# A new step order on all four engines of a graph and LSTM layer stack

### What is the reference?

```python
h = relu(layernorm(x)); x = x + L0(h)   # two adjacency products, three sigmoid gates, relu
h = relu(layernorm(x)); x = x + L1(h)   # diag, upper, lower part of adj, each with its own W
h = relu(layernorm(x)); x = x + L2(h)
h = relu(layernorm(x)); x = x + L3(h)   # Wh = h W; softmax over j of masked leaky_relu(s1_i + s2_j); attention @ Wh

def L2(h):
    h = relu(adj @ (h @ Wg0 + bg0)); h = relu(adj @ (h @ Wg1 + bg1))
    for p in (1, 2, 3, 4):              # window length
        wins = h[:, :nw * p].reshape(B * nw, p, 128)       # nw = 128 // p
        for t in range(p):              # c, hh start at zero
            i, f, g, o = split(wins[:, t] @ Wih[p-1].T + hh @ Whh[p-1].T + bias)
            c = sigmoid(f) * c + sigmoid(i) * tanh(g); hh = sigmoid(o) * tanh(c)
        h[:, p-1 : nw*p : p] = hh
    return h
```

### What was edited?

The numbers of PLAN are new for all four engines, and so the order of the steps in each engine's list. No step, tile, wait or instruction is added or taken out. The diff is cut to the start of the TensorE and VectorE lists and to their last stages; the lists of ScalarE and GpSimd, and the other stages, are renumbered in the same way.

```diff
 PLAN = {
     "pe": {
         "const": {
-            "warm1": (1350,), "warm0": (4259,), "colsum": (6400,),
+            "warm1": (1557,), "warm0": (5873,), "colsum": (8529,),
...
         },
         "pair": {
-            "3.0xig": (84147, 94634), "3.0xfo": (85072, 96683), "3.1xig": (86392, 97146), "3.1xfo": (87318, 98071),
-            "3.1rig": (88243, 99066), "3.1rfo": (89366, 100190), "3.2xig": (90687, 102712), "3.2xfo": (91810, 103637),
-            "3.2rig": (93511, 104562), "3.2rfo": (95559, 105686),
+            "3.0xig": (84663, 92007), "3.0xfo": (86445, 92925), "3.1xig": (86904, 96669), "3.1xfo": (87822, 97587),
+            "3.1rig": (88740, 98505), "3.1rfo": (89872, 99637), "3.2xig": (91089, 100854), "3.2xfo": (93384, 102480),
+            "3.2rig": (94405, 103992), "3.2rfo": (95537, 105124),
         },
         "last": {
-            "4.0xig": (107697, 101314, 111399, 112834), "4.0xfo": (108405, 102022, 112144, 113815),
-            "4.1rig": (119473, 106809, 114505, 118585), "4.1rfo": (119917, 107253, 114949, 119029),
-            "4.2xig": (123993, 109095, 116281, 120801), "4.2xfo": (127150, 109803, 116989, 121953),
-            "4.2rig": (127858, 110511, 117697, 122661), "4.2rfo": (128301, 110955, 118141, 123549),
-            "4.3rig": (131554, 115393, 121509, 126262), "4.3rfo": (131998, 115837, 123105, 126706),
+            "4.0xig": (107152, 101772, 111144, 112446), "4.0xfo": (108679, 103398, 111852, 113154),
+            "4.1rig": (120909, 106256, 113784, 117888), "4.1rfo": (121357, 106704, 114232, 118772),
+            "4.2xig": (123409, 107971, 115576, 119220), "4.2xfo": (124553, 109273, 116284, 121805),
+            "4.2rig": (125261, 110248, 116992, 122513), "4.2rfo": (125709, 110696, 117440, 122961),
+            "4.3rig": (129636, 114680, 120013, 126157), "4.3rfo": (130084, 115128, 120461, 126605),
         },
         "att": {
-            "h": (135204, 120361, 125822, 129882), "hT01": (140640, 128746, 133532, 135644),
-            "hT23": (141415, 128966, 134270, 136595), "wh01": (141699, 130322, 134760, 137970),
-            "wh23": (142356, 130765, 135864, 138414), "z": (142866, 132442, 136880, 139194),
-            "aT01": (147619, 138858, 144400, 144914), "aT23": (148206, 140284, 145134, 145501),
-            "num01": (148560, 140860, 145785, 146229), "num23": (149147, 143956, 146726, 147170),
+            "h": (133645, 118336, 124117, 129200), "hT01": (139217, 127053, 130532, 134621),
+            "hT23": (139833, 127271, 132068, 135929), "wh01": (140212, 128137, 132447, 136147),
+            "wh23": (141108, 128585, 133197, 136911), "z": (141556, 130750, 134839, 138127),
+            "aT01": (145880, 136595, 142646, 143323), "aT23": (146464, 137397, 142864, 144182),
+            "num01": (146746, 137679, 143605, 144464), "num23": (147320, 140660, 144912, 145360),
         },
     },
...
     "dve": {
         "const": {
-            "half": (750,), "warm": (751,), "identr": (1634,), "fst": (3760,), "fag": (4265,), "fve": (4514,),
-            "ebH": (6400,), "in0": (6603,), "ebL": (6739,), "colsum": (8235,), "rsL": (8671,), "in1": (8875,),
-            "a_in": (9197,), "out0": (9401,), "out1": (10314,), "a_out": (10635,), "biasH": (17999,),
-            "biasL": (20410,), "W3H": (20615,), "bgH": (28971,), "bgL": (34086,), "gb": (37194,), "gbO": (37398,),
-            "gbIF": (40117,), "W4H": (53999,), "w1": (57214,), "w2": (62223,), "maskr": (70834,), "w2r": (96278,),
-            "w2b": (101453,), "w1r": (114435,),
+            "half": (877,), "warm": (878,), "identr": (1614,), "fst": (3195,), "fag": (3694,), "fve": (3943,),
+            "ebH": (6346,), "in0": (6553,), "ebL": (6685,), "colsum": (8953,), "rsL": (9291,), "in1": (9492,),
+            "a_in": (9816,), "out0": (10019,), "out1": (10272,), "a_out": (11887,), "biasH": (22416,),
+            "biasL": (24842,), "W3H": (25044,), "bgH": (32529,), "bgL": (32781,), "gb": (50470,), "gbO": (51337,),
+            "gbIF": (51421,), "W4H": (51500,), "w1": (68715,), "w2": (95118,), "maskr": (96177,), "w2r": (98406,),
+            "w2b": (104335,), "w1r": (126441,),
...
         },
         "att": {
-            "x3": (135893, 121214, 126480, 130524), "st3": (136618, 122026, 127292, 131336),
-            "ag3": (137511, 123290, 128798, 132229), "ve3": (137892, 123671, 129179, 132610),
-            "ee": (144158, 133734, 138172, 140486), "lr": (144882, 134691, 138897, 141210),
-            "n0": (145490, 135299, 139504, 141892), "nm": (146603, 136501, 141818, 142603),
-            "r01": (149217, 142678, 146677, 147390), "out01": (149411, 142872, 146871, 147584),
-            "r23": (149930, 144765, 147467, 148103), "out23": (150124, 146084, 148180, 148699),
+            "x3": (134443, 119066, 124754, 129837), "st3": (135166, 119871, 125685, 130560),
+            "ag3": (136043, 122027, 126632, 131519), "ve3": (136424, 122494, 127302, 131986),
+            "ee": (142916, 132343, 136578, 139487), "lr": (143641, 133250, 137303, 140212),
+            "n0": (144245, 133854, 137907, 140816), "nm": (144955, 135045, 139199, 142108),
+            "r01": (147394, 138496, 144834, 145537), "out01": (147587, 138689, 145027, 145730),
+            "r23": (148097, 141405, 145609, 146240), "out23": (148290, 141598, 146312, 146822),
         },
     },
...
```

More of the change, by code:

```diff
@@ L107 @@
         "const": {
-            "warm1": (1350,), "warm0": (4259,), "colsum": (6400,),
+            "warm1": (1557,), "warm0": (5873,), "colsum": (8529,),
         },
         "front": {
[L111 to L116, removed]
+            "outb": (8753, 12006, 15982, 19958), "inb": (9217, 12470, 16446, 21280),
+            "hT": (9725, 12934, 16910, 21744), "in": (10252, 14228, 18204, 22180),
+            "gates": (11110, 15086, 19062, 25469), "out": (13370, 17346, 20422, 31680),
+            "z0": (23038, 29285, 35458, 48123), "z1": (23593, 29804, 35977, 48642),
+            "z2": (24431, 30642, 36815, 50057), "z3": (24950, 31161, 37334, 50576),
+            "sem": (26365, 32538, 38749, 52487),
         },
         "gcn": {
-            "q": (37257, 41043, 48620, 61495), "w0": (41931, 42866, 54865, 63787), "w1": (43826, 44760, 57204, 65784),
-            "w2": (45741, 46676, 59496, 68790),
+            "q": (37853, 41669, 49161, 61619), "w0": (42565, 43493, 56103, 64261), "w1": (44421, 45317, 58423, 66947),
+            "w2": (46331, 47227, 60723, 69259),
         },
         "lstm": {
[5 rows of a table removed]
[5 rows of a table added]
         },
         "pair": {
-            "3.0xig": (84147, 94634), "3.0xfo": (85072, 96683), "3.1xig": (86392, 97146), "3.1xfo": (87318, 98071),
-            "3.1rig": (88243, 99066), "3.1rfo": (89366, 100190), "3.2xig": (90687, 102712), "3.2xfo": (91810, 103637),
-            "3.2rig": (93511, 104562), "3.2rfo": (95559, 105686),
+            "3.0xig": (84663, 92007), "3.0xfo": (86445, 92925), "3.1xig": (86904, 96669), "3.1xfo": (87822, 97587),
+            "3.1rig": (88740, 98505), "3.1rfo": (89872, 99637), "3.2xig": (91089, 100854), "3.2xfo": (93384, 102480),
+            "3.2rig": (94405, 103992), "3.2rfo": (95537, 105124),
         },
         "last": {
[5 rows of a table removed]
[5 rows of a table added]
         },
         "att": {
[5 rows of a table removed]
[5 rows of a table added]
         },
@@ L150 @@
         "const": {
-            "fh0": (7300,), "semH": (15953,), "Wg0H": (33235,), "W2H": (40604,), "W1H": (41137,),
+            "fh0": (801,), "semH": (13911,), "Wg0H": (28355,), "W2H": (37081,), "W1H": (38438,),
         },
         "front": {
[6 rows of a table removed]
[6 rows of a table added]
         },
         "gcn": {
-            "qH": (38347, 42133, 53255, 62585), "y0": (43068, 44028, 56003, 64924),
-            "hin": (52758, 48759, 60872, 70398),
+            "qH": (40901, 42765, 51680, 62823), "y0": (43695, 44623, 57394, 65391),
+            "hin": (49242, 50109, 61819, 70355),
         },
         "lstm": {
[7 rows of a table removed]
[7 rows of a table added]
         },
         "pair": {
[4 rows of a table removed]
[4 rows of a table added]
         },
         "last": {
[10 rows of a table removed]
[10 rows of a table added]
         },
         "att": {
[5 rows of a table removed]
[5 rows of a table added]
         },
@@ L201 @@
         "const": {
-            "half": (750,), "warm": (751,), "identr": (1634,), "fst": (3760,), "fag": (4265,), "fve": (4514,),
-            "ebH": (6400,), "in0": (6603,), "ebL": (6739,), "colsum": (8235,), "rsL": (8671,), "in1": (8875,),
-            "a_in": (9197,), "out0": (9401,), "out1": (10314,), "a_out": (10635,), "biasH": (17999,),
-            "biasL": (20410,), "W3H": (20615,), "bgH": (28971,), "bgL": (34086,), "gb": (37194,), "gbO": (37398,),
-            "gbIF": (40117,), "W4H": (53999,), "w1": (57214,), "w2": (62223,), "maskr": (70834,), "w2r": (96278,),
-            "w2b": (101453,), "w1r": (114435,),
```

(28 more changed lines are left out.)

### What does the profiler show before the change?

One profiled execution on the slowest core, in us unless ns is written; L12 is line 12 of the kernel. 1 busy time (PEld: TensorE's weight loads), 2 busy tenths in 40 slices (PEclk: granted clock), 3 DMA queues, 4 the chain that ended last, 5 costly groups with the idle time before them and its releaser, 6 DMA issues.

```text
span 157.0 us, 2879 instructions; the slowest of 8 cores (156.1 to 157.0 us)
## 1 busy us (share of the span) xinstructions
PE 147.8 (94%) x929; PEld 123.0 (78%) x929; DVE 124.1 (79%) x431; ACT 121.0 (77%) x321; POOL 30.2 (19%) x54
## 2 busy tenths in 40 slices
PE   6979999999999999999999998999999978989991
PEld 2446767978989998789899976978999978767671
DVE  4587999999675179668788689697897889998793
ACT  3247899988869747969994883955779799999970
POOL 2633263051594035000000000000000031403000
PEclk9999999999999999999999999999999999999997
DMA  3779600000000000000000000000000000000125
GB/s 100 198 173 272 237 17 0 2 0 0 6 0 0 0 4 2 0 0 0 4 0 0 0 2 0 4 0 2 0 0 4 0 0 0 4 0 2 33 71 165
DMA packets 7183, 5.12 MB, mean 33 GB/s; under 512 B 768, under 2 KB 6144, under 8 KB 7168
## 3 DMA queue, kind: packets, MB, share of 16 engines
q1 hardware_dynamic: 7168, 4.94, 11.3%
HBM read 3.89 MB, written 1.05 MB: 31 GB/s over the span
## 4 chain that ended last, share of the span: by engine, by line
PE 61%; DVE 16%; ACT 14%; POOL 3%; issue 3%; DVEq 0%; POOLq 0%; ACTq 0%
PE bank L1103 15%; PE bank L1097 7%; ACT h L846 7%; PE bank L1089 7%; PE bank L1091 7%; PE bank L991 4%; PE bank L1056 3%; PE bank L1045 3%; PE bank L983 2%; DVE xin L833 2%; POOL rs L494 2%; PE bank L1214 2%; PE bank L1220 2%; PE bank L1083 2%; PE bank L1078 2%
## 5 line engine op out<-in xcount | busy, mean ns | idle before, releaser
L907 ACT ACTIVATE z<-bank,gb 128x128 f32<-128x128 f32 (+3 forms) x102 | 42.4, 464 | 10.0 <-PE bank L1103 8.3
L1103 PE MATMUL bank<-e,WhhT 128*128 128x128 f32 (+2 forms) x160 | 29.9, 332 | 0.6 <-DVE e L774 0.5
L1103 PEld LDWEIGHTS bank<-e,WhhT 128*128 128x128 f32 x160 | 23.1, 191 | 4.0 <-DVE e L774 1.1
L494 POOL TENSOR_TENSOR rs<-ve,half 128x4 f32<-128x4 f32 (+1 forms) x17 | 17.4, 1025 | 43.4 <-DVE ve L576 38.4
L1089 PE MATMUL bank<-hH,WihH 128*128 128x256 f32 (+2 forms) x72 | 22.1, 325 | 0.0
L846 ACT ACTIVATE h<-x,nb,rs 128x128 f32<-128x128 f32 x48 | 20.2, 488 | 1.3 <-POOL nb L498 1.2
L1091 PE MATMUL bank<-hH,WihL 128*128 128x256 f32 (+2 forms) x72 | 20.5, 300 | 0.0
L1097 PE MATMUL bank<-hL,WihH 128*128 128x256 f32 (+2 forms) x72 | 17.4, 305 | 0.1
L1089 PEld LDWEIGHTS bank<-hH,WihH 128*128 128x128 f32 x72 | 13.6, 189 | 0.8 <-issue 0.2
L1091 PEld LDWEIGHTS bank<-hH,WihL 128*128 128x128 f32 x72 | 13.6, 190 | 0.6
L1097 PEld LDWEIGHTS bank<-hL,WihH 128*128 128x128 f32 x72 | 11.6, 189 | 1.4 <-DVE hL L737 0.5
(11 more groups left out here) (143 smaller groups left out, 339.3 us busy)
## 6 DMA issues: line engine op xcount, KB each, us to landing
xin<-in_x SPq DMA_DIRECT2D x8, 128.0 KB, 4.8
WihT<-in_wih_t SPq DMA_DIRECT2D x1, 1024.0 KB, 11.9
out<-xin SPq DMA_DIRECT2D x8, 128.0 KB, 1.9
WhhT<-in_whh_t SPq DMA_DIRECT2D x1, 768.0 KB, 11.8
rows_bc<-in_rows SPq DMA_DIRECT2D x1, 320.0 KB, 7.4
mats<-in_sem_gcn_w SPq DMA_DIRECT2D x1, 320.0 KB, 9.1
graph_t<-in_graph SPq DMA_DIRECT2D x1, 256.0 KB, 4.4
attW<-in_att_w SPq DMA_DIRECT2D x1, 64.0 KB, 9.3
```

Source lines behind the costliest of these rows:

```text
L494: return g.tensor_tensor(rs[c][:, of], ve[c][:, 0, of], half[:, of], ALU.pow)
L907: return a(dst, src, ACT.Tanh, bias=gb[:, p - 1, which:which + 1], scale=(1.0 if which == G else 0.5) * (1.0 if p == 1 else 0.5))
L1103: ins = mm_(dst, weights[:, which * P:(which + 1) * P], x_, start=False, stop=True, skip_group_check=True)
```

### How long did it take before?

| | us |
|---|---|
| median of 3 runs | 159.01 (158.98 to 159.12) |
| the profiled execution, its span on the slowest core | 157.0 |
| spans of the 8 cores | 156.1 to 157.0 |
| TensorE busy | 147.8 (94%) |
| VectorE busy | 124.1 (79%) |
| ScalarE busy | 121.0 (77%) |
| GpSimd busy | 30.2 (19%) |
| TensorE on the chain that ended last | 61% |

### Faster or slower?

Change in run time: -0.65%.

The kernel with the new order takes 158.35 us (median of 20 runs), the kernel before, run beside it, 159.20 us: ratio 0.9935, 95% interval 0.9918 to 0.9952, that is 1.0 us off (0.8 to 1.3). The two intervals overlap at 1.1 to 1.3 us off.

The account below looks back on a forecast made before the run. The prediction took TensorE to bound the kernel nearly everywhere, so only gaps could shrink: 0.4 + 0.5 + 0.4 = 1.3 us off 159.01, giving 157.7 us, range 156.6 to 159.1 us.

Parts of the forecast that it names:

- First step: Windows of 3: input products of pair 1 fill TensorE's 0.51 us wait before 3.2rig of pair 0; 0.4 us back.
- Second step: Last LSTM stage into attention: chain 2's 0.87 us wait goes, chain 3's 0.43 us stays; net 0.5 us.
- growth of 0.4 us that was allowed: Before chain 3's transposes: the 0.43 us wait stays and may grow by 0.4, with four short steps instead of five.
- Third step: Final softmax of chain 0: chain 1's 0.52 us VectorE output step leaves its place between n0 and nm; 0.4 us.
- Fourth: Start keeps its first TensorE steps and late column-sum remainder; saturated front and GCN stages exchange equals; nothing counted.
- the pair stage: The windows of 3, where the forecast counted 0.4 us back from the 0.51 us gap.
- The feared way to the other side: Stretches without gaps: activations of about half a microsecond delay ones TensorE wants; three waits cost 1.6 us; slower chance 0.15.

Follow-up runs that it names:

- a second set of 6: The changed kernel with no further edit, run again for its profile against the kernel before: 157.22 us against 159.09, ratio 0.9901 (0.9870 to 0.9932).

### Why was the prediction right on the whole, and where it was wrong?

The forecast was that only gaps of TensorE could be filled, 1.3 us in all, to 157.7 us. Measured were 1.0 us off in 20 runs (ratio 0.9935, 0.9918 to 0.9952) and 1.6 us (1.1 to 2.1) in a second set of 6, so direction and size are right. The size is so in part by luck: of the three gains that were counted one did not come, and one that was not counted did.

**The main cause** is that TensorE gets through the same instructions sooner in three stretches. By the starts of its instructions, over the 8 cores, it needs 0.52 us less from the first z0 product to the windows of 3, 0.79 us less through the windows of 3, and 0.59 us less from there to the last transposes of hidden states. The view by stretch, before and after by turns (from:to, length, then busy us of TensorE's matmuls and of its weight loads, instructions in brackets), shows the first two of these stretches, with as many instructions before as after:

```profile
23.87:87.28 63.41, 62.79 (x420) 56.57 (x419) 48.41 (x155) 51.39 (x116) 15.13 (x19) 1.00 0.00 1
24.37:87.24 62.87, 62.29 (x420) 56.18 (x419) 48.89 (x151) 52.08 (x118) 15.04 (x19) 1.00 0.00 1
87.28:110.24 22.96, 22.45 (x116) 18.37 (x115) 17.78 (x37) 16.00 (x38) 0.00 (x0) 1.00 0.01 1
87.24:109.41 22.17, 22.17 (x116) 18.41 (x115) 18.45 (x39) 15.64 (x37) 0.00 (x0) 1.00 0.01 1
```

In the windows of 3 the weight loads stand idle for 3.76 instead of 4.59 us, which is the whole gain: there it is waiting that went. In the stretch ahead they stand idle for 6.69 instead of 6.84 us, and most of the 0.5 us lies within the times of the instructions themselves.

That was also taken apart on the chip. With the new order only from the end of the front to the end of the windows of 2, the first stretch was 0.42 us shorter and all stretches behind it as before. With it only in the first part of the windows of 3, that stretch was 0.63 us shorter. With it only behind the middle of the windows of 3, the stretch to the last transposes was 0.58 us shorter. Each of these three kernels alone is within its interval of no change (ratios 0.9986, 0.9986, 0.9984), so their size rests on the traces, one profiled execution of 8 cores for each; the new order up to the middle of the windows of 3 as a whole is clear in the run times too (ratio 0.9944, 0.9924 to 0.9964).

**First step, a 0.51 us gap before 3.2rig of pair 0, counted as 0.4 us: right mechanism, half its size.** The stretch gained 0.79 us, and 0.63 with this part alone changed. The 0.51 us was read from the matmul rows. The weight loads of the same instructions show 0.79 us there and another 0.22 us one step ahead, and both are gone after. The Trainium skill (Perfetto Trace Analysis, Tensor Engine Instruction) says that the end time of a TensorE instruction is estimated by the profiler and not observed. This case fits that: 0.28 us of the weight load's wait lay under matmuls that were drawn as running, and the stretch gained more than the 0.51 us that the matmul rows showed.

**Second step, the passage from the last LSTM stage to attention, counted as 0.5 us: right for the two waits that were named.** The 0.87 us wait before the transposes of chain 2 is gone. The 0.43 us wait of chain 3 became one of 0.54 us two steps earlier, before the wh products of chain 1, within the growth of 0.4 us that was allowed. Net 0.59 us, and one step more (wh23 of chain 2, about 0.5 us of TensorE time) was done before the point that ends the stretch, where it stood behind it in the kernel before. Part of this is owed to where the stretch ends. A third wait of the kernel before lies just ahead of that point and is gone:

```profile
137.72 0.44 PE L983 MATMUL bank<-ident,h 128*128 128x128 f32 x2 [0.40 <-ACT h L846]
```

After, a wait of the same kind, 0.55 us, stands just behind the point and counts in the next stretch. From the windows of 3 to the last product the two stretches together gave 0.63 us, where 0.9 us was counted.

**Third step, the softmax of chain 0 at the end, counted as 0.4 us: wrong.** The output step of chain 1 did leave its place between n0 and nm. In the chain of waits after, n0 and nm are almost adjacent (start, length, engine, tile, line):

```profile
148.45 0.60 DVE n L818
149.05 0.08 DVE rc L828
149.12 0.13 DVE nm L821
149.28 1.29 ACT z L969 x4
```

From z of chain 0 to its last product TensorE took 0.47 us less. But from h to z of chain 0 it took 0.43 us more, though wh23 of chain 2 was already done. num23 of chain 1 (0.45 us) now stands ahead of z, and TensorE waits 0.55 us in this stretch for ScalarE's normed input of chain 3. The stretch from h to the last product is 14.08 us against 14.12. With the tail's order alone changed it was 14.27 us and the kernel 159.25 us against 159.09. The step that failed is that a VectorE step taken off the chain shortens it. Its work has to be released earlier by a TensorE step, which then stands ahead of the chain's own.

**Fourth, that the start and the front, GCN and short LSTM stages exchange equals, because TensorE is busy there for 61.38 of 62.00 us: wrong twice, with opposite signs.** The start costs more. From the first transposes to the first z0 the starts give 13.70 us before and 14.08 after, and 14.08 in the other kernel that has the new start, 13.7 in the four that have the old one. TensorE waits there for ScalarE's copy of the transposes of chain 2:

```profile
20.69 1.03 PE L1013 MATMUL bank<-gate_t,e 128*128 128x3 f32 x8 [0.59 <-ACT e L884]
```

Two things meet in this wait. A pair of edge-bias products of chain 3, which stood between the transposes and the gates of chain 2, now comes behind, so nothing fills the wait. And the copy itself starts 9.66 us behind the first transposes instead of 9.22. On ScalarE it stands behind a step for chain 1 (18.91 us instead of 18.37 on the profiled cores), which waits for VectorE, and VectorE is late since a step of chain 0 (the first line is before, the other two are after):

```profile
15.17 1.14 DVE L708 SCALAR_TENSOR_TENSOR u<-h,gg,u 128x128 f32<-128x128 f32 x4 [0.59 <-ACT u L880]
...
14.96 1.88 DVE L708 SCALAR_TENSOR_TENSOR u<-h,gg,u 128x128 f32<-128x128 f32 x4
...
15.33 1.11 POOL L536 TENSOR_TENSOR a_semL<-a_sem,a_semH 128x384 fp32r<-128x384 f32 x1 [1.15 <-ACT a_semH L861]
```

One of these four VectorE instructions took 1.10 us, the others 0.34, and it ran while GpSimd subtracted for a_semL, which is done at 15.33 us after and at 21.37 us before. All 16 cores of the two kernels with the new start show it (1.08 to 1.10 us), none of the 40 with the old start. That the subtraction holds VectorE up is read from this coincidence; no run moved it alone.

The stages behind it cost less: 0.52 us, of which one wait of a weight load went from 0.49 to 0.18 us; the rest is spread over many steps whose instructions follow each other a little faster, without a wait in the rows, and how much each is worth stays open. Matmul busy time hid all of it: it was 61.38 us before and 61.42 after in the same 62 us. The Trainium skill (Perfetto Trace Analysis, Identifying the Most-Contended Engine) warns that "matmul busy % (`TensorMatrix` occupancy) is not a good measure of how close you are to roofline" and names the busy share of the weight loads instead, beside the share of peak arithmetic. The rows agree in part: in windows of fixed length, over 22 to 84 us the weight loads' busy time rose from 54.40 to 54.67 us, over 84 to 112 us from 23.16 to 23.75.

So the sum held because errors cancelled: the pair stage gave 0.4 us more than was counted, the stages ahead of it 0.5 us that were not counted, while the tail gave nothing for its 0.4 us and the start took 0.3 to 0.4 us. The feared way to the other side, new neighbours that make TensorE wait for ScalarE, did happen: 0.59 us in the start, 0.54 us before the wh products of chain 1 and, in the windows of 3, 0.47 us on the weight loads. It was not often enough to outweigh the rest. (The forecast put this case at 159.4 us; its own 1.6 us on 157.7 us make 159.3.)

Open is why the same change measured 1.0 us in the first set of runs and 1.6 in the second; the intervals overlap, and the traces of the second give 1.6. One difference is on record: in the first set cores 0 to 3 had a granted clock of 0.982 to 0.993 in every run but the one of 293 us, with a median span of the slowest core of 156.1 us, and in the second set no core was under 0.994, with 155.5 us. Whether the kernel before, run beside the first set, had the lower clock too is not known.

### What carries over to other kernels?

Where TensorE bounds the time, compare two orders by the starts of its instructions at a few common steps and look at the idle time of its weight loads; a stretch that its matmul rows show as wholly busy can still hold half a microsecond. The idle time of the weight loads gave the whole gain in the windows of 3, but only 0.15 of 0.5 us in the stretch ahead, so the starts are the measure. Before counting a step as off the critical chain, ask which step has to run earlier to release it, and on which engine that one lands.
A pure reordering can be taken apart on the chip: cut both orders where they have done the same steps and swap the halves. A seam can cost something itself, here up to 0.24 us, so the parts don't add up exactly.

### What did the runs show of the hardware that was not expected?

A wait for a semaphore shows at two sizes in one trace: 0.51 us idle ahead of the matmul and 0.79 us ahead of its weight load, both released by the same VectorE instruction. The saving measured from the starts, 0.63 to 0.79 us, is nearer the weight load's.

A VectorE instruction on three SBUF tiles that otherwise takes 0.34 us took 1.10 us while GpSimd ran a subtraction of two tiles for 1.11 us. The profiled core after shows it a second time: 1.11 us from 33.28 us on, beside a GpSimd subtraction of 1.29 us from 32.95 us on. These two make up 1.5 of the 2.0 us by which VectorE's busy time rose. Moving a step of an engine that is idle for four fifths of the time can so cost something on another engine.
